# Two of the five weight products of a gated graph network by seven block products each in the middle turns, with one adjacency operand reloaded from DRAM every turn

**Profile.** One profiled execution on the slowest core, in us unless ns is written; L12 is line 12 of the kernel. 1 busy time (PEld: TensorE's weight loads), 2 busy tenths in 40 slices (PEclk: granted clock), 3 DMA queues, 4 the chain that ended last, 5 costly groups with the idle time before them and its releaser, 6 DMA issues.

```text
span 1148.8 us, 13859 instructions
## 1 busy us (share of the span) xinstructions
PE 1134.2 (99%) x5145; PEld 944.5 (82%) x5145; DVE 777.1 (68%) x1026; ACT 504.7 (44%) x807; POOL 73.7 (6%) x100
## 2 busy tenths in 40 slices
PE   9999999999999999999999999999999999999995
PEld 9988888888888888888888888888888888888884
DVE  6985755757877566585787665755777757557576
ACT  6654444444444444444434444444444444444432
POOL 1000000000303000000123000000030300000004
PEclk9999999999999999999999999999999999999997
DMA  8543614416656243263664632623557536234152
GB/s 298 200 123 113 183 66 118 114 70 199 221 167 212 93 135 110 74 183 95 198 174 149 227 110 74 183 84 100 138 183 219 194 109 183 72 113 117 67 147 74
DMA packets 95111, 163.36 MB, mean 142 GB/s; under 512 B 9542, under 2 KB 27472, under 8 KB 95056
## 3 DMA queue, kind: packets, MB, share of 16 engines
q1 hardware_dynamic: 92720, 154.96, 44.1%
q0 software_dynamic: 2064, 7.35, 2.0%
q10 hardware_dynamic: 272, 0.26, 0.1%
HBM read 117.45 MB, written 12.58 MB: 113 GB/s over the span
## 4 chain that ended last, share of the span: by engine, by line
PE 96%; DVE 3%; issue 0%; ACT 0%; POOL 0%; POOLq 0%; DVEq 0%; ACTq 0%
PE slot L494 45%; PE slot L504 37%; PE slot L660 10%; PE slot L528 2%; PE slot L544 0%; DVE adj_ops L956 0%; DVE node_tiles L956 0%; PE slot L536 0%; DVE x_in L959 0%; DVE rbuf L1037 0%; DVE rbuf L962 0%; PE slot L554 0%; DVE adj_sums L956 0%; DVE stats L1085 0%; DVE h_nodes L959 0%
## 5 line engine op out<-in xcount | busy, mean ns | idle before, releaser
L504 PE MATMUL slot<-adj_ops,node_tiles 128*128 128x512 f32 x1380 | 320.4, 389 | 0.4 <-ACT held L714 0.4
L504 PEld LDWEIGHTS slot<-adj_ops,node_tiles 128*128 128x128 f32 x1380 | 258.9, 188 | 54.6 <-ACT held L714 0.8
L956 DVE TENSOR_TENSOR agg<-rbuf,agg 128x512 fp32r<-128x512 f32 x92 | 59.8, 691 | 135.9 <-ACT agg L714 135.9
L504 PE MATMUL slot<-adj_sums,node_tiles 128*128 128x512 f32 x552 | 128.9, 389 | 0.0
L494 PE MATMUL slot<-agg,w4T_hi 128*128 128x512 f32 x384 | 126.0, 389 | 0.0
L494 PE MATMUL slot<-agg,w5T_hi 128*128 128x512 f32 x384 | 126.0, 389 | 0.0
L494 PE MATMUL slot<-node_tiles,u3T_hi 128*128 128x512 f32 x384 | 126.0, 389 | 0.0
L494 PE MATMUL slot<-agg,dzT_hi 128*128 128x512 f32 x384 | 126.0, 389 | 0.0
L504 PEld LDWEIGHTS slot<-adj_sums,node_tiles 128*128 128x128 f32 x552 | 103.6, 188 | 21.5
L660 PE MATMUL slot<-agg,u5T_hi 128*128 128x512 f32 x368 | 117.0, 389 | 0.0
L1225 DVE TENSOR_TENSOR rbuf<-rbuf,hT 128x1024 f32<-128x1024 f32 x48 | 58.8, 1224 | 79.3 <-ACT rbuf L784 79.3
(11 more groups left out here) (122 smaller groups left out, 1610.1 us busy)
## 6 DMA issues: line engine op xcount, KB each, us to landing
adj_ops<-saved_A SPq DMA_DIRECT2D x45, 2048.0 KB, 10.1
h_nodes<-rbuf SPq DMA_DIRECT2D x368, 64.0 KB, 5.7
x_in<-in_x_dram SPq DMA_DIRECT2D x7, 1024.0 KB, 10.9
hT<-x_res SPq DMA_DIRECT2D x112, 64.0 KB, 2.0
x_res<-in_x_dram SPq DMA_DIRECT2D x7, 1024.0 KB, 5.9
out_dram<-x_res POOLq DMA_DIRECT2D x7, 1024.0 KB, 6.2
saved_A<-adj_ops SPq DMA_DIRECT2D x2, 2048.0 KB, 14.9
weight_rows<-in_L_gnn_w_w_dram SPq DMA_DIRECT2D x3, 512.0 KB, 12.6
```

Source lines behind the costliest of these rows:

```text
L504: last = nc.tensor.matmul(ps, node[:, low, cols], mov[:, k, :], start=not adds and k == n == 0, stop=k == KC - 1 and n == 2, skip_group_ch ...
L956: return nc.vector.tensor_tensor(dst, src, hi.bitcast(F32), ALU.subtract)
```

**Starting point.**

- median of three runs: 1151.51 us
- profiled execution, its time and span: 1150.62 us, 1148.8 us
- PE busy: 1134.2 us (99%), 5145 matmuls recorded
- DVE busy: 777.1 us (68%)
- ACT busy: 504.7 us (44%)
- chain that ended last: PE 96%, DVE 3%
- mean granted TensorE clock: 0.995 of full speed
- HBM: 113 GB/s over the span

**Computes.**

```python
h = x
for _ in range(3):
    a_in = jnp.einsum('nm,bmd->bnd', adj, h)
    a_out = jnp.einsum('nm,bmd->bnd', adj, h)
    av = jnp.concatenate([a_in, a_out], axis=-1)
    z = jax.nn.sigmoid(_lin(av, w3_w, w3_b) + _lin(h, u3_w, u3_b))
    r = jax.nn.sigmoid(_lin(av, w4_w, w4_b) + _lin(h, u3_w, u3_b))
    hv = jnp.tanh(_lin(av, w5_w, w5_b) + _lin(r * h, u5_w, u5_b))
    h = (1.0 - z) * h + z * hv
out = _layernorm(x + h)
```

**Change tried.** In the turns pos 1 to 4 of each pair (16 of the 24) w4 and w5 act on the aggregate by seven products of single 128 x 128 blocks instead of eight. Sums of blocks of each weight are made once, saved to DRAM and brought into the x_in tile in each pair. Sums of the aggregate's blocks (D1 to D4) are made in each such turn and split into high and low parts; the parts lie in the place of the adjacency operand S4, which is therefore read back from DRAM (2 MB) at the end of the turn. Partial outputs that serve two outputs are copied out of the accumulator by ScalarE and added by VectorE. The next item's load moves from pos 1 to pos 4, and the making of its feature blocks from pos 4 to pos 5. The products with u3, dz and u5 and the aggregate are computed as before.

```diff
+SPLIT = ("w4", "w5")
+
+DONE = ("R1", "R5", "R2", "V1", "R6", "V5", "V2", "V6")
+KEPT = ("R1", "R5", "V1", "R6", "V5", "R7", "V6", "V7")
+WHOLE = ("RZ", "RY", "VZ", "RW", "VY", "VW")
...
+        saved_S4 = nc.dram_tensor("saved_S4", [P, 2, KC, CH], F32, kind="Internal").ap()
+        saved_sums = nc.dram_tensor("saved_sums", [P, KT * D], F32, kind="Internal").ap()
+
         slot = [ctx.enter_context(nc.psum_tensor(f"slot{i}", [P, DT, CH], F32)) for i in range(4)]
         X, Z, Y = slot[0][:, 0, :], slot[0][:, 1, :], slot[1][:, 0, :]
+        RY, RW, RZ, RX = (slot[2 + c][:, a, :] for c in range(CHUNKS) for a in range(DT))
+        VY, VW, VZ, VX = (slot[c][:, a, :] for c in range(CHUNKS) for a in range(DT))
...
+            sp.wait_ge(s_sums_lo, len(SPLIT))
+            sp.dma_start(saved_sums, h_nodes[:].rearrange("p i a k d -> p (i a k d)")).then_inc(s_sums_saved, DMA)
...
+                if pos == 0:
+
+                    if first:
+                        sp.wait_ge(s_S_lo, 2)
+                        sp.dma_start(saved_S4, whole_home(S4)).then_inc(s_S4, DMA)
+                        sp.wait_ge(s_sums_saved, DMA)
+                    sp.wait_ge(s_T["T3"], g + 1)
+                    sp.wait_ge(s_op_lo["B22"], g + 1)
+                    sp.dma_start(weight_sums_in[:].rearrange("p k d -> p (k d)").bitcast(F32), saved_sums).then_inc(s_sums_in, DMA)
+                if splits(pos):
+
+                    sp.wait_ge(s_Va, nth(g, 1))
+                    sp.wait_ge(s_whole, nth_whole(4 * p + pos, "VW"))
+                    sp.dma_start(whole_home(S4), saved_S4).then_inc(s_S4, DMA)
...
+            def quarter(ps, w, m, moving_, opens=True):
+
+                block = {1: (1, 0), 2: (0, 0), 4: (0, 1)}
+                total = {5: 0, 6: 1, 7: 2, 3: 3}
+
+                def stationary(low):
+                    if m in block:
+                        a, o = block[m]
+                        return (w_hi[w], w_lo[w])[low][:, a, o * P:(o + 1) * P]
+                    return sums_of(weight_sums_in[:], w, low)[:, total[m] * P:(total[m] + 1) * P]
+
+                for n, (low, mov) in enumerate(((0, 0), (1, 0), (0, 1))):
+                    last = nc.tensor.matmul(ps, stationary(low), moving_[mov], start=opens and n == 0, stop=n == 2,
+                                            skip_group_check=True)
+                return last
+
+            def C_parts(c, a):
+                return agg[:, c, 0, a, :], agg[:, c, 1, a, :]
+
+            def D_parts(m):
+                return D_part(m, 0), D_part(m, 1)
+
+            def S_block(ps, c, a, opens):
+
+                for k in range(DT):
+                    for n, (w_, low) in enumerate(((w_hi, 0), (w_lo, 0), (w_hi, 1))):
+                        last = nc.tensor.matmul(ps, w_["u3"][:, k, a * P:(a + 1) * P], moving(c, low)[:, k, :],
+                                                start=opens and k == n == 0, stop=k == DT - 1 and n == 2,
+                                                skip_group_check=True)
                 return last
...
+                    pe.wait_ge(s_S4, DMA * (1 + 4 * p + max(pos - 1, 0)))
...
+                def split_weights():
+                    k = 4 * p + pos
+                    pe.wait_ge(s_sums_in, DMA * (p + 1))
+                    pe.wait_ge(s_step, nth(g - 1, 1))
+                    pe.wait_ge(s_h_lo, nth(g, 1))
+                    S_block(RZ, 1, 0, True)
+                    pe.wait_ge(s_C_lo[1][1], g + 1)
+                    quarter(RX, "w4", 1, C_parts(1, 1)).then_inc(s_split, 1)
+                    pe.wait_ge(s_D_lo, nth_D(k, 1))
+                    quarter(RY, "w4", 5, D_parts(1)).then_inc(s_split, 1)
+                    pe.wait_ge(s_C_lo[1][0], g + 1)
+                    quarter(RZ, "w4", 2, C_parts(1, 0), opens=False).then_inc(s_split, 1)
+                    pe.wait_ge(s_cand, nth4(g - 1, 1, 1))
+                    quarter(VX, "w5", 1, C_parts(1, 1)).then_inc(s_split, 1)
+                    pe.wait_ge(s_kept, nth_kept(k, "R5"))
+                    S_block(RY, 0, 0, False)
+                    S_block(RW, 0, 1, False).then_inc(s_S, 1)
+                    pe.wait_ge(s_C_lo[0][0], g + 1)
+                    quarter(RY, "w4", 3, C_parts(0, 0), opens=False)
+                    pe.wait_ge(s_kept, nth_kept(k, "R1"))
+                    pe.wait_ge(s_D_lo, nth_D(k, 2))
+                    quarter(RX, "w4", 6, D_parts(2), opens=False).then_inc(s_split, 1)
+                    pe.wait_ge(s_D, 4 * k)
+                    quarter(VY, "w5", 5, D_parts(1)).then_inc(s_split, 1)
+                    pe.wait_ge(s_C_lo[0][1], g + 1)
+                    quarter(VZ, "w5", 2, C_parts(1, 0)).then_inc(s_split, 1)
+                    pe.wait_ge(s_kept, nth_kept(k, "R6"))
+                    pe.wait_ge(s_D_lo, nth_D(k, 3))
+                    quarter(RX, "w4", 7, D_parts(3), opens=False).then_inc(s_R, 1)
+                    pe.wait_ge(s_kept, nth_kept(k, "V5"))
+                    quarter(VY, "w5", 3, C_parts(0, 0), opens=False)
+                    pe.wait_ge(s_kept, nth_kept(k, "V1"))
+                    quarter(VX, "w5", 6, D_parts(2), opens=False).then_inc(s_split, 1)
+                    pe.wait_ge(s_kept, nth_kept(k, "R7"))
+                    S_block(RX, 1, 1, False).then_inc(s_S, 1)
+                    pe.wait_ge(s_D_lo, nth_D(k, 4))
+                    quarter(RX, "w4", 4, D_parts(4), opens=False).then_inc(s_R, 1)
+                    pe.wait_ge(s_kept, nth_kept(k, "V6"))
+                    quarter(VX, "w5", 7, D_parts(3), opens=False).then_inc(s_Va, 1)
+                    do_Z(0)
+                    pe.wait_ge(s_kept, nth_kept(k, "V7"))
+                    quarter(VX, "w5", 4, D_parts(4), opens=False).then_inc(s_Va, 1)
+                    do_Z(1)
+                    pe.wait_ge(s_whole, nth_whole(k, "VY"))
+                    pe.wait_ge(s_whole, nth_whole(k, "VW"))
+                    V_from_h(0)
+                    pe.wait_ge(s_whole, nth_whole(k, "VZ"))
+                    V_from_h(1)
+
+                if splits(pos):
+                    block_products()
+                    split_weights()
...
+                def D_hi(m):
+                    copy(D_part(m, 0), D_whole(m)).then_inc(s_D_hi, 1)
+
+                def split_hi():
+                    k = 4 * p + pos
+                    act.wait_ge(s_D, 4 * k - 3)
+                    D_hi(1)
+                    act.wait_ge(s_P[4], g)
+                    C_hi(1, 0, X)
+                    act.wait_ge(s_D, 4 * k - 2)
+                    D_hi(2)
+                    act.wait_ge(s_split, nth_split(k, "R1"))
+                    act.wait_ge(s_prep, EXCHANGE * (g + 2))
+                    copy(kept_R1, RX).then_inc(s_kept, 1)
+                    act.wait_ge(s_split, nth_split(k, "R5"))
+                    copy(RW, RY).then_inc(s_kept, 1)
+                    act.wait_ge(s_D, 4 * k)
+                    D_hi(3)
+                    D_hi(4)
+                    act.wait_ge(s_split, nth_split(k, "V1"))
+                    copy(kept_V1, VX).then_inc(s_kept, 1)
+                    C_hi(0, 1, Y)
+
+                def split_gates():
+                    k = 4 * p + pos
+
+                    def r_of(c, a):
+                        return nc.scalar.activation(gates(c)[:, a, :], slot[2 + c][:, a, :], ACT.Sigmoid,
+                                                    bias=bias[:, 1, a:a + 1])
+
+                    B11_hi()
+                    act.wait_ge(s_split, nth_split(k, "R6"))
+                    copy(kept_R6, RX).then_inc(s_kept, 1)
+                    act.wait_ge(s_split, nth_split(k, "V5"))
+                    copy(VW, VY).then_inc(s_kept, 1)
+                    act.wait_ge(s_whole, nth_whole(k, "RY"))
+                    r_of(0, 0)
+                    act.wait_ge(s_R, nth(g, 0))
+                    copy(kept_R7, RX).then_inc(s_kept, 1)
+                    act.wait_ge(s_split, nth_split(k, "V6"))
+                    copy(kept_V(0), VX).then_inc(s_kept, 1)
+                    act.wait_ge(s_whole, nth_whole(k, "RW"))
+                    r_of(0, 1).then_inc(s_r, 1)
+                    act.wait_ge(s_whole, nth_whole(k, "VZ"))
+                    act.wait_ge(s_R, nth(g, 1))
+                    r_of(1, 0)
+                    r_of(1, 1).then_inc(s_r, 1)
+                    act.wait_ge(s_Va, nth(g, 0))
+                    copy(kept_V(1), VX).then_inc(s_kept, 1)
+                    T1_T2_hi()
+                    act.wait_ge(s_Z, nth(g, 0))
+                    rh_hi(0)
+                    z(0)
+                    B21_B22_hi()
+                    act.wait_ge(s_Z, nth(g, 1))
+                    rh_hi(1)
+                    z(1)
+                    for c in range(CHUNKS):
+                        act.wait_ge(s_V, nth(g, c))
+                        for a in range(DT):
+                            candidate(c, a).then_inc(s_cand, 1)
...
+            def weight_sums(k, whole):
+
+                dve.wait_ge(s_w_whole, k + 1)
```

(140 more changed lines are left out.)

**Effect.** The edit saved 1.2% of the run time.

The changed kernel takes 1137.49 us (median of four runs, 1136.46 to 1140.06) against 1151.19 us for the kernel before (now four runs): a ratio of 0.9883, 95% interval 0.987 to 0.9895. The profiled execution has a span of 1135.5 us at a mean granted clock of 0.996.

A forecast was written before the change was run, and what follows sets the result against it. The prediction took TensorE to bound the kernel throughout: 1151.5 us less 21.8 us for fewer matmuls, plus 3 us (some 2 of waits, 1 at the start), gave about 1132.5 us, range 1128 to 1146.

The forecast's parts named there:

- TensorE bounds the kernel, and six matmuls fewer in 16 turns are worth 21.8 us: Middle turns: TensorE runs 204 matmuls in 46.24 us without a gap; six fewer save 1.36 us a turn, 21.8 us.
- The added work of VectorE and ScalarE lies off the path: Middle turns: VectorE gains 8.4 us on 28.3, ScalarE 7.5 us on 20.0; both stay below 45 us.
- the thin places: Later turnarounds of one accumulator and low parts of r times h, said to be ready 0.3 to 1 us ahead of TensorE.
- the way to a slower kernel: Copies and adds between products of one accumulator hold TensorE 2 us a turn: +10 us, 1162 us; slower given 0.05.
- 0.1 to 0.2 us of waits a turn, some 2 us in all: Allowance in the changed turns for TensorE waits, because operands come out only 0.3 to 1 us ahead of it.
- D1's own low part: After the add at 456.13: ready at about +4.0 us, while TensorE reaches the first product with D1 at about +4.8.
- the later turnarounds: Middle turns: further reuses of one accumulator between block products, said to come out 0.3 to 1 us ahead of TensorE.
- 1 us at the start for the weight sums: Opening of the kernel: making the sums of weight blocks was allowed 1 us in all.
- The reload of S4: End of each changed turn: has from the end of w5's sums until the next turn's sixth block product.

**Why the prediction was right in its range and 5 us too low.**

The kernel became 13.7 us faster (1151.19 to 1137.49 us) because TensorE, which sets the time, has six matmuls fewer in each of 16 turns, worth 21.8 us; some 8 us of that was lost again, nearly all in two waits on VectorE that the prediction had at 3 us.

- *TensorE bounds the kernel, and six matmuls fewer in 16 turns are worth 21.8 us.* Right, and the main cause of the gain. A middle turn (pos 1 to 4) went from 46.24 to 45.14 us, and to 44.88 us, exactly 198 matmuls of 0.2267 us, once one late operand was moved. With six matmuls put back into each middle turn, all else as changed, the kernel took 1161.08 us, slower than before (1150.99 us): without fewer matmuls there is no gain.
- *The added work of VectorE and ScalarE lies off the path.* Right for the bulk of it. VectorE gained 37.04 - 28.27 = 8.8 us a turn (8.4 were forecast) and ScalarE 26.04 - 19.96 = 6.1 us (7.5 forecast). The copies and adds between products of one accumulator, named as the thin places and as the way to a slower kernel, cost nothing: matmuls there stay 0.2267 us apart.
- *0.1 to 0.2 us of waits a turn, some 2 us in all.* This term was too small, and its place was not among those named. The loss was 0.26 to 0.30 us a turn, about 4.5 us, all at the first weight product behind the block products. It waits for the low part of h for the second chunk, which VectorE now makes behind D1, the first of the new sums of aggregate blocks. In the kernel before, that part was ready 0.70 us ahead of the product's first matmul; D1 puts it back by 0.73 us. The step that failed is the order: the prediction sets D1's own low part and the later turnarounds against TensorE, and does not name the operand that D1 pushes back. The weight load, which starts ahead of its matmul, waits too. With the low part ahead of D1 the kernel took 1133.87 us in place of 1137.49 (ratios to before 0.9849 against 0.9883, intervals apart); with another product run first on TensorE and VectorE as it was, 1134.24 us. In the first of these the load starts 0.22 us ahead of its matmul (455.76 and 455.98), in the changed kernel 0.03 us (456.51 and 456.54). The Trainium skill, "TensorE: Matmul & The Clock Gate", section "Architectural detail: the array is 16× 32×32, not 1× 128×128", says that TensorE's queue can pull weight loads ahead of matmuls in flight; the trace agrees, by those 0.22 us.
- *1 us at the start for the weight sums.* Too small by 2 to 3 us. The sums alone, put into the kernel before with nothing using them, made it 4.0 us slower (1154.98 us), some of it by a lower granted clock behind the wait; in the changed kernel's profile, without that, the opening lasts 3.4 us longer. VectorE has little room in the opening: a 1.80 us wait for ScalarE's copies, two groups of sums of about 1.1 us and 1.2 us of low parts push the low part of h for the first turn from 43.08 to 46.54 us, and TensorE waits 2.56 us for it. In the kernel before that part was ready only 0.23 us ahead of TensorE. The prediction gives no working for this term, and none of the rows that it reads is from the opening.
- *The sum.* 1151.0 - 21.8 + 4.5 + 4.0 = 1137.7 us; measured 1137.49 us. The forecast of 1132.5 us had 3 us where 8.5 stand. So close a sum is partly luck, since the 4.0 us hold some loss of clock that the changed kernel's profile does not show. By the profiled executions the middle turns lose about 4.6 us, the opening 3.4 us (the first middle turn's block products begin at 83.88 in place of 80.45) and other turns 0.8 us, and the end is 0.3 us shorter: 21.8 - 4.6 - 3.4 - 0.8 + 0.3 = 13.3 us, which is the difference of the spans (1148.8 and 1135.5 us). Some 0.45 us of the 0.8 us stands at one block product (316.87), which begins as the transfer of another adjacency operand, issued at 303.13, lands after 13.6 us; its cause was not tested. The reload of S4 was called harmless, and TensorE shows no wait of note for it; it was not tried alone.

**What to carry to other kernels.**

Where one engine is the chain, work taken from it counts in full, but a first product behind a stage boundary whose wait stands ahead of its weight load needs its operands earlier than its matmul: by the load's lead, here 0.22 us. When work is put on an engine with room on average, look for the stretches without room, the opening above all. Each operation set ahead of another pushes that one back too, so its reader is to be checked as well (here 0.73 us against a slack of 0.70 us), and the order of two operations on the helper engine may be all it takes to remove it.

**What the runs showed of the hardware that was not expected.**

One idle stretch of 2.56 us can cost more than itself. With the weight sums alone put into the kernel before, TensorE, busy at full clock until then, stood idle and came back at a granted clock of 0.50, its lower level of 1.2 GHz, and the 84 matmuls behind it took 20.94 us. In the profiled execution of the changed kernel, after the same idle time, the same 84 matmuls took 19.37 us, and the windows view of that kernel shows the full clock (window, us, PE, PEld, DVE, ACT, POOL busy with counts, granted clock, DMA share, GB/s):

```profile
45.00:47.00 2.00, 0.25 (x2) 0.00 (x0) 2.00 (x2) 2.00 (x2) 0.00 (x0) 1.00 0.26 111
47.00:49.00 2.00, 1.19 (x5) 1.01 (x6) 2.00 (x4) 0.31 (x1) 0.00 (x0) 1.00 0.01 4
49.00:51.00 2.00, 2.00 (x11) 1.63 (x10) 2.00 (x2) 0.06 (x1) 0.00 (x0) 1.00 0.03 8
```

The difference is 20.94 - 19.37 = 1.6 us. The three other kernels that were profiled with this wait (the low part ahead of D1, another product first, six matmuls back) had the drop too: the granted clock at 49 to 51 us was 0.52, 0.50 and 0.50, and the 84 matmuls took 20.95 to 20.96 us. So four of five profiles show it. That it comes in some executions and not in others may be part of the changed kernel's spread of 3.6 us over four runs; that is not shown, as the clock by stretch is known for one execution of each kernel only.
